# A four-layer graph network on one core: layer 0's node pass is split between its edge pass and its message pass, and layer 1 takes its targets' rows in order

**Trace summary.** One profiled execution on the slowest core, in us unless ns is written; L12 is line 12 of the kernel. 1 busy time (PEld: TensorE's weight loads), 2 busy tenths in 40 slices (PEclk: granted clock), 3 DMA queues, 4 the chain that ended last, 5 costly groups with the idle time before them and its releaser, 6 DMA issues. The chain is left out here.

```text
span 5327.0 us, 84934 instructions
## 1 busy us (share of the span) xinstructions
PE 3559.3 (67%) x17859; PEld 2583.2 (48%) x17859; DVE 3210.4 (60%) x13500; ACT 2330.0 (44%) x5969; POOL 3841.2 (72%) x3233
## 2 busy tenths in 40 slices
PE   4555400266579998664883006999999599993997
PEld 3444300144457776443662004777777366662443
DVE  2233354398845554763666435998999455657876
ACT  1111100176757776431221003888888466662222
POOL 6787667688877785776663775888888577770655
PEclk7666655688889998776997557999999788886998
DMA  2333211366556665652220113333231355551332
GB/s 73 86 85 85 64 24 31 85 175 171 154 144 171 169 171 153 173 154 65 71 69 21 30 31 82 86 89 85 82 92 55 88 150 149 151 148 47 93 87 67
DMA packets 369596, 533.85 MB, mean 100 GB/s; under 512 B 170433, under 2 KB 187998, under 8 KB 369203
## 3 DMA queue, kind: packets, MB, share of 16 engines
q1 hardware_dynamic: 189744, 400.56, 25.8%
q0 software_dynamic: 176880, 128.30, 10.6%
q10 hardware_dynamic: 2578, 1.19, 0.1%
HBM read 298.38 MB, written 244.72 MB: 102 GB/s over the span
## 5 line engine op out<-in xcount | busy, mean ns | idle before, releaser
L692 POOL DMA_INDIRECT e_xs<-x_after,e_ixs x600 | 727.8, 1213 | 283.8 <-issue 158.3
L498 POOL DMA_INDIRECT agg<-m_ro,m_pcols x400 | 482.4, 1206 | 244.8 <-DVE m_pcols L488 124.5
L692 POOL DMA_INDIRECT e_xd<-x_after,e_ixd x400 | 485.5, 1214 | 122.0 <-issue 116.5
L769 ACT COPY e_xsT<-e_ps_s 128x500 f32<-128x500 f32 x200 | 113.6, 568 | 908.2 <-PE e_ps_s L707 904.0
L847 DVE COPY e_xdT<-e_ps_d 128x500 f32<-128x500 f32 x200 | 135.2, 676 | 569.5 <-PE e_ps_d L713 568.7
L498 POOL DMA_INDIRECT out_x<-m_u_o,m_pcols x200 | 239.7, 1198 | 275.8 <-issue 177.7
L513 PE MATMUL c_ps<-m_ro,carry_f 125*125 125x128 f32 x4 | 1.5, 485 | 649.9 <-PEq L1036 649.9
L707 PE MATMUL e_ps_s<-ident,e_xs 125*128 125x125 f32 x800 | 166.8, 347 | 379.6 <-DMA e_xd<-in_x,e_ixd 225.5
L1734 PE MATMUL n_ps_v<-n_w,n_hid 128*125 128x128 f32 x3200 | 377.5, 277 | 11.8 <-DVE n_v L1833 7.9
L1734 PEld LDWEIGHTS n_ps_v<-n_w,n_hid 128*125 128x125 f32 x3200 | 358.5, 188 | 29.0 <-DVE n_v L1833 9.3
L1727 PE MATMUL n_ps_f<-n_hT,n_w 128*128 128x500 f32 x800 | 354.0, 586 | 0.0
(11 more groups left out here) (347 smaller groups left out, 11522.3 us busy)
## 6 DMA issues: line engine op xcount, KB each, us to landing
n_s<-agg SPq DMA_DIRECT2D x100, 448.0 KB
x_after<-n_o SPq DMA_DIRECT2D x100, 448.0 KB
e_lone_x<-x_after SPq DMA_DIRECT2D x200, 224.0 KB
agg<-e_zero SPq DMA_DIRECT2D x50, 448.0 KB
n_x<-in_x SPq DMA_DIRECT2D x50, 448.0 KB
xd_rows<-e_xd SPq DMA_DIRECT2D x100, 224.0 KB
x_after<-e_lone_o SPq DMA_DIRECT2D x100, 224.0 KB
m_x<-xd_rows SPq DMA_DIRECT2D x100, 224.0 KB
```

Of the source, the lines that this page charges most:

```text
L498: self.nc.gpsimd.indirect_dma_start(dst, bass.IndirectOffsetOnAxis(cols[:, slot, k:k + 1], 0), ro[:, slot, k, :], None, bounds_check=N_NOD ...
L692: nc.gpsimd.indirect_dma_start(rows[:, slot, k, :], None, x_in, bass.IndirectOffsetOnAxis(ix[:, slot, k:k + 1], 0)).then_inc(got[slot], 16)
L769: A.copy(xsT[:, st.slot(ER)], ps_s[:, :, 0:P]).then_inc(ev_s, 1)
```

**Old kernel.**

| what | value |
|---|---|
| time, median of 3 runs | 5322.72 us (5322.67 to 5328.3) |
| profiled execution, its own time | 5329.02 us |
| span of its trace | 5327.0 us |
| TensorE (PE) busy | 3559.3 us, 67% |
| VectorE (DVE) busy | 3210.4 us, 60% |
| ScalarE (ACT) busy | 2330.0 us, 44% |
| GpSimd (POOL) busy | 3841.2 us, 72% |
| layer 0's gathers on GpSimd, first and last start | 26.04 and 632.64 us |
| layer 0's first scatter | 692.48 us |

**Computes.**

```python
# layer 0: attention over the edges, its own norm (gamma, beta) inside
h_src, h_dst = x @ W_src, x @ W_dst
e     = leaky_relu(h_src[src] + h_dst[dst], 0.2)
s     = einsum('ehd,hd->eh', e, attn)              # 8 heads
alpha = segment_softmax(s, dst)
out   = segment_sum(h_src[src] * alpha, dst) @ W_out + b_out
out   = out + x
out   = (out - mean(out)) * rsqrt(var(out) + 1e-5) * gamma + beta
x     = layernorm(x + out)
# layer 1: gated sum
m     = sigmoid(x[src] @ WB + x[dst] @ WC + edge_attr @ WE + biases) * (x[src] @ WA + bA)
x     = layernorm(x + relu(segment_sum(m, dst) + x @ Wres + bres))
# layers 2 (attention and feed-forward) and 3 (relational attention) follow
```

**Patch.**

`nodes_simple` is gone. Layer 0's edge pass takes two node steps in each of its steps (`LoneNodes0`): all nodes are updated as if they had no edge. A new `attention_update` takes the place of layer 0's message pass: it computes the finished rows of nodes with edges (`SelfUpdate0`) and scatters those. Target rows gathered in the edge pass are stored to `xd_rows` and read back there. It also stores `y_rows`, so layer 1's edge pass now runs with `spread` and gathers sources only. `attention_fix` finishes the targets whose edges cross a row of the layout.

The inner norm is computed by products: `center0` is the identity less 1/128, `wo0` is `W_out` with each row's mean taken off, and both stand a second time with `gamma` multiplied in. One product gives the centered rows and the scaled centered rows; ScalarE squares and sums the first. `beta` is added to the rows ahead, and subtracted again from the transposed rows through a bias column.

```diff
 # edge_pass
-        hold = 2 if l == 0 else 1
+        hold = 1
-            ps_s, ps_d = self.ps(c2, pre + "ps_s", [128, G, 128]), self.ps(c2, pre + "ps_d", [128, G, 128])
-            ps_h = [self.ps(c2, pre + f"ps_h{k}", [128, 512]) for k in range(2 if l == 1 else 4)]
+            ps_s = self.ps(c2, pre + "ps_s", [128, G, 128])
+            ps_d = ps_s if l == 0 else self.ps(c2, pre + "ps_d", [128, G, 128])
+            ps_h = [self.ps(c2, pre + f"ps_h{k}", [128, 512]) for k in range(2 if l < 2 else 4)]
...
+                    def turn_s(st):
+                        st.arrived(pe, got, n_got)
+                        if st.has(1):
+                            pe.wait_ge(lone.ev, st.j * 2)
+                        for k in range(G):
+                            i = nc.tensor.transpose(ps_s[:, k, 0:P], xs[:, st.slot(XR), k, :], ident[0:P, 0:P])
+                        i.then_inc(tr_s, 1)
+                    def turn_d(st):
+                        pe.wait_ge(lone.ev, st.j * 2 + 1)
...
+                    if l == 0:
+                        pipeline(pe, ESTEPS, EU, [(0, turn_s)], [(2, [
+                            (1, lambda st: lone.center(pe, st)), (0, lambda st: lone.turn(pe, st))])], [(0, turn_d), (1, products)])
...
+                    if l == 0:
+                        beside = [(2, [(4, lambda st: lone.core.ln.root(act, st)), (6, lambda st: lone.scale(act, st)),
+                                       (0, lambda st: lone.evac(act, st)), (1, lambda st: lone.core.square(act, st)),
+                                       (1, lambda st: lone.core.root(act, st))])]
...
+                    if l == 0:
+                        beside = [(2, [(0, lambda st: lone.shift(dve, st)), (3, lambda st: lone.core.inverse(dve, st)), (6, lambda st: lone.core.ln.inverse(dve, st)),
+                                       (4, lambda st: lone.stats(dve, st)), (3, lambda st: lone.norm(dve, st)),
+                                       (6, lambda st: lone.core.ln.negated(dve, st)), (4, lambda st: lone.core.ln.aggregate(dve, st))])]
 # attention_layer
-            self.message_pass(l, keep, S, F, H, self.agg, D)
+            if l == 0:
+                self.recycle()
+                self.attention_update(keep, S, F)
+            else:
+                self.message_pass(l, keep, S, F, H, self.agg, D)
 # attention_update
+                    pipeline(sp, ESTEPS, EU, [(0, load), (4, spool), (10, keep_rows)])
...
+                    pipeline(pe, ESTEPS, EU, [(5, lambda st: up.center(pe, st)), (5, rows), (4, turn_x), (4, turn_f)])
...
+                    pipeline(act, ESTEPS, EU, [(8, lambda st: up.core.ln.root(act, st)), (5, lambda st: up.core.square(act, st)),
+                                               (5, lambda st: up.core.root(act, st)), (4, lambda st: up.evac_x(act, st)),
+                                               (4, lambda st: up.evac_f(act, st)), (9, scale), (5, lambda st: up.shift(act, st))])
...
+                    pipeline(dve, ESTEPS, EU, [(9, lambda st: up.core.ln.inverse(dve, st)), (6, lambda st: up.core.inverse(dve, st)), (9, columns),
+                                               (9, lambda st: up.core.ln.negated(dve, st)), (6, lambda st: up.norm(dve, st)),
+                                               (3, add), (2, make), (7, lambda st: up.stats(dve, st)), (1, weigh),
+                                               (7, lambda st: up.core.ln.aggregate(dve, st)), (0, invert)])
...
+                    pipeline(pool, ESTEPS, EU, [(0, lambda st: self.scatter(pool, st, pcols, up.o, self.x[1], put, copied, go, [(up.core.ln.scaled, 1)]))])
...
+            self.attention_fix(ro)
 # gated_layer
-            self.edge_pass(1, keep)
+            self.edge_pass(1, keep, spread=True)
 # run
             self.attention_layer(0)
-            self.nodes_simple()
             self.recycle()
+class DoubleNorm:
...
+    def square(self, act, st):
+        st.ready(act, self.centered)
+        st.freed(act, self.rooted, LR)
+        for k in range(self.g):
+            c = self.tile(st, k)[:, 0:D]
+            i = self.b.nc.scalar.activation(c, c, ACT.Square, accum_out=self.ss[:, st.slot(LR), k:k + 1])
+        i.then_inc(self.squared, 1)
...
+    def norm(self, dve, st, x, y):
+        st.ready(dve, self.inverted)
+        for k in range(self.g):
+            i = self.b.nc.vector.scalar_tensor_tensor(out=y[:, k, :], in0=self.tile(st, k)[:, D:2 * D], scalar=self.rs[:, st.slot(LR), k:k + 1],
+                                                      in1=x[:, k, :], op0=ALU.mult, op1=ALU.add)
+        i.then_inc(self.normed, 1)
...
+class LoneNodes0:
...
+    def shift(self, dve, st):
+        x = self.x[:, st.slot(self.XN)]
+        st.arrived(dve, self.got, 32)
+        self.b.nc.vector.tensor_tensor(x, x, over_tiles(self.beta[:]), ALU.add).then_inc(self.shifted, 1)
+    def turn(self, pe, st):
+        st.ready(pe, self.shifted)
+        pe.wait_ge(self.ev_d if st.q % 2 else self.ev_s, st.i * (st.unroll // 2) + st.q // 2 + 1)
...
+    def evac(self, act, st):
+        st.ready(act, self.turned)
+        st.freed(act, self.core.centered, 2)
+        self.b.nc.scalar.activation(self.xT[:, st.slot(2)], self.ps_t[:, :, 0:P], ACT.Identity, bias=self.bcol[:, 0:1]).then_inc(self.ev, 1)
+    def center(self, pe, st):
+        st.ready(pe, self.ev)
+        st.freed(pe, self.core.normed, 2)
+        for k in range(G):
+            i = self.b.nc.tensor.matmul(self.core.tile(st, k), self.xT[:, st.slot(2), k, :], self.b.center0[:], start=True, stop=True)
+        i.then_inc(self.core.centered, 1)
...
+class SelfUpdate0:
...
+    def center(self, pe, st):
+        mm, kw, slot = self.b.nc.tensor.matmul, dict(skip_group_check=True), st.slot(self.ring)
...
+        for k in range(self.g):
+            mm(self.core.tile(st, k), self.xT[:, slot, k, :], self.b.center0[:], start=True, stop=False, **kw)
+            i = mm(self.core.tile(st, k), self.fT[:, slot, k, :], self.b.wo0[:], start=False, stop=True, **kw)
+        i.then_inc(self.core.centered, 1)
```

More of the change, by code:

```diff
@@ L96, in pair_sent, with pipeline @@
             eng.wait_ge(sems[self.slot(ring) // 2], self.visits(ring) * 32)
-def pipeline(eng, total, unroll, stages, beside=()):
-    streams = [(1, stages), *beside]
-    most = max(-(-lag // rate) for rate, of in streams for lag, _ in of)
+def pipeline(eng, total, unroll, stages, beside=(), middle=()):
+    every = [(1, 0, stages)]
+    for n, (rate, of) in enumerate(beside):
+        for s in range(rate):
+            every.append((rate, s, of))
+            if n == 0 and s == 0:
+                every.append((1, 0, middle))
+    most = max(-(-lag // rate) for rate, _, of in every for lag, _ in of)
     warm = unroll * (1 + -(-most // unroll))
     def peeled(t):
[L106 to L111, removed]
+        for rate, s, of in every:
+            for lag, fn in of:
+                n = t * rate + s - lag
+                if 0 <= n < total * rate:
+                    fn(Step(n // (unroll * rate), n % (unroll * rate), unroll * rate))
     if total <= warm:
@@ L120, in pipeline @@
         for r in range(unroll):
[L121 to L126, removed]
+            for rate, s, of in every:
+                for lag, fn in of:
+                    q, u = r * rate + s, unroll * rate
+                    back = (lag - q + u - 1) // u if lag > q else 0
+                    fn(Step(i - back if back else i, q - lag + back * u, u))
     for t in range(total, total + most):
@@ L568, in load_y @@
                     if st.has(XR):
+                        if l == 1:
+                            st.sent(sp, spooled, 32)
+                            sp.sem_inc(freed_y, 1)
                         st.freed(sp, spread_to, XR - 1, G)
@@ L638, in _ @@
                 def _(sp):
-                    for to, of in W:
-                        sp.dma_start(to, of).then_inc(weights, 16)
+                    with nc.allow_non_contiguous_dma(reason="columns of biases"):
+                        for to, of in W:
+                            sp.dma_start(to, of).then_inc(weights, 16)
                     stages = [(0, lambda st: load_y(sp, st))] if spread else []
@@ L727, in products @@
                             st.ready(pe, ev_e)
-                        if l == 0:
-                            st.freed(pe, act_done, hold, per)
                         for k in range(G):
+                            if l == 0 and k % 2 == 0 and st.has(1):
+                                pe.wait_ge(act_done, (st.j - 1) * per + k // 2 + 1)
                             if l == 1 and k % 2 == 0 and st.has(1):
@@ new lines, in attention_fix, with _ @@
+    def attention_fix(self, ro):
+        nc, a, pre = self.nc, self.a, "f0_"
+        with ExitStack() as ctx:
+            sb = lambda name, shape: self.sb(ctx, pre + name, shape)
+            x, s = sb("x", [P + 1, 1, D]), sb("s", [P, 1, D])
+            up = SelfUpdate0(self, ctx, pre + "u_", 1, 1, 1)
```

(199 more changed lines are left out.)

160 lines of the change are left out of this document (146 added, 14 removed).

**After the run.** Change in run time: +7.8%.

The changed kernel takes 5738.85 us (5731.49 to 5747.23, 4 runs) against 5323.96 us for the kernel before (4 runs): 1.0778 times the time before, 95% interval 1.0760 to 1.0797. The forecast was 5,025 us.

A forecast was written before the change was run, and what follows sets the result against it. The prediction took VectorE, at 12.9 us a step against GpSimd's 12.1, to bound layer 0's edge pass. It summed 455 - 93 - 95 + 30, about 300 us less, to 5,025 us, range 4,920 to 5,120.

The forecast's parts named there:

- the node pass would go: Node pass after layer 0's message pass, running alone from about 1,010 to 1,465 us: removed, saving about 455 us.
- layer 0's pass would be bound by VectorE at 12.9 us a step: Layer 0's edge pass: VectorE 12.9 us a step, above GpSimd's 12.1; with gaps 14 us, 700 us in all, +93.
- turns on the shared PSUM bank: Layer 0's edge pass: ScalarE, TensorE, VectorE in lockstep, 24 us a step, kernel about 5,510 us; slower at all: chance 0.04.
- the update which takes the message pass's place would cost 95 us more: Message pass: VectorE about 6.6 us a step against GpSimd's 6.0; with gaps, pipeline fill, row-end repair and a barrier, +95.
- layer 1, with half its gathers, would gain 30 us: Layer 1's edge pass: half the gathers go, but TensorE is busy 47.9 of 50 us, so only -30 us.

**Why the prediction was wrong.**

The kernel became slower (5,739 against 5,324 us) because layer 0's edge pass, which now also updates all nodes, went from 607 to 1,336 us (first to last gather). SyncE issues loads and stores in one order, each load of node rows stood behind a store that waited for ScalarE's scaling, and that scaling waited for VectorE (in every second case by way of TensorE), which waited for the load before it. Every half step, one of the two node steps in a step, held a whole load. Issuing the store two node steps later, one number, took 541 us off the changed kernel.

Point by point:

- That the node pass would go, about 455 us: right. The stretch from layer 0's first scatter to layer 1's first gather fell by 441 us, and it holds the longer update.
- That layer 0's pass would be bound by VectorE at 12.9 us a step, taken as 14, +93 us: this is the step that failed. It added busy times and allowed for gaps, and asked of no engine what it waits for in the new order. The pass took 26.7 us a step, +729 us. The work itself was no obstacle: with the store later, the zeroing later and the gather columns two steps ahead, with the same work and bytes, the pass takes 12.5 us a step and the kernel 5,032 us. The forecast's sum was the price of the work; the kernel paid for the order. That 5,032 us is so near the forecast 5,025 us is in part luck: the pass then cost 17 us where 93 were forecast, and layer 1 lost 49 us where 30 were to be gained.
- The 12.9 us were too many as well. In the kernel with all three edits VectorE is busy 292 of 400 us at 12.5 us a step, about 9.1 us a step. Its records overlap: their durations add up to some 390 us in those 400. In the changed kernel's timeline four norms of 0.34 us each fill 1.11 us, and four statistics of 0.27 us fill 0.84 us. GpSimd's 12.1 us are the limit once the waits are gone.
- That a slower outcome would come by turns on the shared PSUM bank, at 24 us a step: the size was near (26.7 us), and that is luck, for the main cause was another. With a bank of its own for the targets the kernel was 72 us faster and VectorE still waited 8.6 us for each load; with the bank still shared and the three edits of order the step took 12.5 us. (The forecast's own terms give about 5,526 us for this outcome, not 5,510.)
- That the update which takes the message pass's place would cost 95 us more (pipeline fill, VectorE's work, repair, barrier): too much. From the end of the softmax to the first scatter it took 48 us against 6, and the stretch behind it fell by 441 us against the 455 us of the node pass: 42 and 14, some 56 us in all. The other 25 of the 67 us before the first scatter are mostly the longer end of layer 0's edge pass (37 against 16 us after the last gather). A step of the update took 6.45 us (155 scatters in 250 us), near the 6.6 us given to VectorE, but VectorE was busy for only 5.0 us of it and TensorE for 5.4.
- That layer 1, with half its gathers, would gain 30 us: wrong, it lost 49 us, by the same kind of wait. Its target rows' load stood behind a store that waited for ScalarE. With gathers put back there the kernel was 62 us faster; with that store issued later, on top of the later store and zeroing in layer 0, it was 53 us faster than with those two alone. Its pass then took 656 us, against 658 us with all gathers before the change: halving the gathers bought nothing here, where TensorE is busy 477 of 500 us.

Issuing the store later did not alone bring layer 0's pass to 12.5 us a step; it took 16.3. Two waits lay behind it. Taking away only the first, the zeroing of `agg` that stood ahead of the load, changed almost nothing (5,194 against 5,197 us); writing the gathers' index columns two steps ahead as well took off 161 us. Whether the columns would bring anything without the later store, or the zeroing is needed for those 161 us, was not tried, so these prices hold in this order only.

The Trainium skill, "Perfetto Trace Analysis", section "DMA Optimizations", suggests, for loops above all, to give one DMA-issuing engine the inputs and another the outputs, "to allow more dynamic spread". Here SyncE issued both and stood before stores for 744 of 1,000 us with the loads behind them, but no run used a second engine. The Trainium skill, "DMA: Bandwidth & Descriptors", section "Rules for kernel authors", says to issue a transfer early and wait for it late. The run in which the store was issued later, so that the loads behind it went out earlier, agrees, by 541 us.

**What to carry to other kernels.**

When work is moved beside other work, write down each engine's order for one step, also that of the engine that issues the transfers, and follow the circle: what must land before the first operation, which store stands ahead of its load, and what that store waits for. A ring of ten slots fetches nothing ahead if the load is issued behind a store whose data are made in the same step. Busy times, overlaps counted once, give the floor; the lags between a load and its use, and between an index and its gather, decide whether the floor is reached, and after one circle is opened the next may hold nearly the same time.

**What the hardware showed that was not expected.**

- A square with a running sum on ScalarE is two records: 265 ns for the 125x128 operation and 185 ns for the read of the accumulator (200 each, layer 0's edge pass). They overlap: four squares with their reads take 1.23 us (715.21 to 716.44 us).
- A load of 250 KB (224 KB and 26 KB) was used by VectorE 3.1 us after its first issue where only a store of node rows had been issued just before it (721.07 to 724.18 us), and 4.8 us after it (705.02 to 709.84 us) where the zeroing and the store of target rows had been issued as well; that first issue itself took 1.10 us, against 0.34.
- With the same work TensorE's granted clock, as a mean over the stretch, was 0.66 in layer 0's pass when it was busy 444 of 1,000 us (about 11.9 us a step) and 0.89 when it was busy 293 of 400 us (about 9.2 us a step). In the first the wait for the load held the step, in the second nearly GpSimd's pace.
